# GRU and RK4 scan on eight cores: q as one reduction over PSUM columns, tanh parts on VectorE, squares on ScalarE, y on GpSimd

## The chip, the cores and the metric

One Trainium2 chip, all 8 cores (two dies of four), each with its own 8 of the 64 batch rows and no exchange between them. The metric is the device time in microseconds of the slowest core; the kernel before takes 478.76 us, the median of 3 runs (478.36 to 480.17). TensorE is called PE in the rows, VectorE DVE, ScalarE ACT, GpSimd POOL, SyncE SP.

## The reference

For each of T = 64 time steps: a GRU cell gives a hidden state h (512 wide), x1 = x + h is the drive of an oscillator layer, which takes one RK4 step, and the output is x1 + q.

```python
def cell(h, x):
    gi, gh = x @ W_ih + b_ih, h @ W_hh + b_hh
    r, z = sigmoid(i_r + h_r), sigmoid(i_z + h_z)
    n = tanh(i_n + r * h_n)
    return (1.0 - z) * n + z * h

def derivative(q, p, drive):
    dq = q - q ** 3 / 3.0 - p + drive + tanh(q) @ coupling.T + bias
    dp = EPSILON * (q + ALPHA - BETA * p)
# RK4 with DT = 0.01: derivative at (q, p), twice at half a step, once at a full
# step; q and p are the weighted sums, each clipped to +-20; h, q and p start
# from cond_2048 (64, 512); x is (64, 64, 512)
```

## The kernel before

Activations lie transposed: the 512 features are 4 blocks (K = 4) of 128 partitions, each with the core's 8 batch rows (B = 8), so that a state is a tile of 128 x 32. Weights are 128 x 128 blocks, stationary on TensorE; the activations stream past.

fp32 precision comes from fp16 pairs. `split_hi` (ScalarE) casts to fp16 with the sign turned; `split_lo` (VectorE, a multiply-add with an accumulator, L504, and so followed by a short accumulator read of its own) keeps the rest times 2^11. The moving operand of a block, `th16` or `h16`, has 40 columns: low part, high part, 24 zeros. A product is two matmuls (`products`, L250): low weights by 32 columns (high part, zeros), high weights by all 40. In PSUM the low and the high sums come to stand in different columns, the low ones 2^11 too large, and two reads on VectorE join them: one for low (times 2^-11), one for high.

A time step t has four RK4 stages s = 0 to 3. In each stage TensorE runs `coupling(t, s)` (L267): 32 products of `tanh(q)` with the coupling matrix, in two output halves (banks ps_rk0, ps_rk1), waiting for the high parts of tanh first and the low parts after them. Between the couplings it runs the GRU's gates of the next time step, u = t + 1: r behind stage 0, n behind stage 1, z behind stage 2; behind stage 3, in 36 steps, a piece of the projection x @ W_ih (`project`, L321).

The stage on the other engines. ScalarE (`tanh_half`, L413) writes tanh(q) of each half twice: as negated fp16 into `th16`, and as fp32 into PSUM (`ps_th`). VectorE makes the low fp16 part (`tanh_lo`, L576); `stage_part` (L596) and `stage_rest` (L601) make everything of the stage that isn't coupling (`rest`), from q squared, which GpSimd makes (`square`, L798). When a half's sums are done, `stage_low` (L607) and `stage_end` (L614) make q of the next stage, half by half: low 0, low 1, q 0, q 1. Stage 0 begins from q_raw, whose clipped copy is q 0 (`clip_q`, L580).

Around it: e is drive and bias of the step (`drive`, L620); y is q less the recovery variable's b, of each stage (`next_y`, L626 on VectorE from v, which GpSimd makes in `q_less_b`, L809); `stage_given` (L631) joins what a stage knows ahead of its own sums. On GpSimd stage 1's block is square, v, q_step = q1 - q0, q_step_e = q_step + e, store_out (L848 to L854). On ScalarE stage 1's block is the tanhs, r_tanh (which waits for r_sum), q_third from q_step_e, and in 12 steps a piece of half_x (L465 to L472); stage 2's tanhs stand behind it.

What sets the order: nothing but the text of each engine's block. Every engine runs its own list in order, and an instruction that waits for a semaphore holds up all behind it on that engine. VectorE's list is L706 to L772, ScalarE's L450 to L487, GpSimd's L829 to L873. In the first 48 steps VectorE has, once a step in stage 1, a piece to store or to split (`store_gi`, `split_x_lo`, L724 to L727): gi pieces in 36 of them, x pieces in 12.

Of the kernel before, what the change touches and what calls it, by code (L numbers as in the profile page):

```python
# [48 lines left out]
def gru_rk4_kernel(nc, x_in, cond_in, wih_in, whh_in, cpl_in, bih_in, bhh_in, bias_in, out):
# [18 lines left out]
    LO, HI, ZERO = slice(0, B), slice(B, 2 * B), slice(2 * B, W16)  # L68

    with ExitStack() as ctx:  # L70
# [3 lines left out]
        def bank(name):  # L74
            return ctx.enter_context(nc.psum_tensor(name, [P, 512], F32))
# [39 lines left out]
        sq, part, rest, low = sb("sq", [P, KB]), sb("part", [P, KB]), sb("rest", [P, KB]), sb("low", [P, KB])  # L115
# [4 lines left out]
        v = sb("v", [P, 3, KB])  # L120
# [101 lines left out]
        def _(sp):  # L222
# [26 lines left out]
        def _(pe):  # L249
# [100 lines left out]
            for k in range(K):  # L350
# [4 lines left out]
                first_gate(k, GATE, ps_gi[0], z_done)  # L355
# [20 lines left out]
        def _(act):  # L376
            def split_hi(dst, src, done):
                nc.scalar.activation(dst, src, ACT.Copy, scale=-1.0).then_inc(done, 1)
# [7 lines left out]
            def scale_x(c, k):  # L386
# [63 lines left out]
            for t in range(T):  # L450
# [4 lines left out]
                if u < T:  # L455
                    hidden_hi(u)
# [457 lines left out]
```

## Time and profile before

| | |
|---|---|
| median of 3 runs | 478.76 us (478.36 to 480.17) |
| profiled execution | 477.83 us |
| its span, slowest core (core 4) | 476.0 us |
| spans of the cores | 471.6 to 476.0 us |
| mean granted clock, die 0 / die 1 | 0.978 / 0.976 of full speed |
| busy: PE / DVE / ACT / POOL | 89% / 90% / 57% / 68% of the span |
| largest group, coupling matmuls | 8192 in two groups, 145.4 and 149.2 us busy, 177 and 180 ns each (they overlap) |
| tanh_lo and its like, 16 columns | 512, 169 ns each, and an accumulator read of 81 ns behind each |
| low reads / q reads, 16 columns | 171 / 168 ns each |
| squares on POOL | 256, 260 to 273 ns each |

Busy times of one engine's instructions overlap by some 0.05 to 0.1 us, so a share of 90% isn't an engine that is full. The first 35 us load and split the weights and project the first chunk; the 64 steps follow.

### The profile page before, as it was taken

Reading aid. Unit: us, or ns where it says so; the run is one execution under the profiler, and the core shown is the slowest. Engines: PE = TensorE matmul, PEld = TensorE weight load, DVE = VectorE, ACT = ScalarE, POOL = GpSimd, SP = SyncE. Lnnn points to the kernel's source line nnn. Section 1 sums busy time; section 2 is a strip of 40 time slices with the busy share of each in tenths; the row PEclk is TensorE's granted clock in tenths of the full one; section 3 lists DMA queues with packets and bytes.
Section 4 is the critical chain, followed back from the end, with each engine's and each line's share of the span. In section 5 each row is a group of like instructions: output and inputs, shape, how many; then the busy total and the mean of one; then the engine's idle time right before and its main releaser. Section 6 shows DMA issues by size and latency. Waiting matters only on the chain.

```text
span 476.0 us, 37670 instructions; the slowest of 8 cores (471.6 to 476.0 us)
## 1 busy us (share of the span) xinstructions
PE 421.3 (89%) x14720; PEld 402.5 (85%) x14720; DVE 427.9 (90%) x3966; ACT 269.1 (57%) x1822; POOL 324.8 (68%) x1348
## 2 busy tenths in 40 slices
PE   2739899998998899999899899999999889888985
PEld 1639899988998898998899889998998888888984
DVE  3699999998999999999899999999999999999996
ACT  4685566555555555655555556555555555555552
POOL 0107777776777777777677777777777777777774
PEclk9958999999999999999999999999999999999997
DMA  8960000000000000000000000000000000000000
GB/s 204 289 220 5 6 11 6 11 5 5 12 5 12 6 9 8 5 10 6 10 6 11 6 6 11 6 10 6 12 5 6 10 5 12 5 10 8 10 6 10
DMA packets 6803, 11.92 MB, mean 25 GB/s; under 512 B 1504, under 2 KB 3552, under 8 KB 6624
## 3 DMA queue, kind: packets, MB, share of 16 engines
q1 hardware_dynamic: 6624, 9.50, 7.0%
q8 instruction: 116, 1.90, 1.7%
q14 instruction: 63, 0.52, 0.3%
HBM read 8.45 MB, written 1.05 MB: 20 GB/s over the span
## 4 chain that ended last, share of the span: by engine, by line
PE 41%; DVE 37%; ACT 9%; issue 6%; SPq 3%; DMA 3%; POOL 0%; POOLq 0%; DVEq 0%
PE ps_rk L254 25%; PE ps_rz L254 11%; DVE th L508 6%; DVE low L493 5%; ACT th L416 4%; DVE part L497 4%; PE ps_n L254 3%; DVE rest L493 3%; DVE q L493 3%; DMA whh_raw<-whh_in 3%; ACT z_tanh L407 3%; DVE z_part L497 2%; DVE b_raw L493 2%; DVE y L493 2%; DVE n_reset L497 2%
## 5 line engine op out<-in xcount | busy, mean ns | idle before, releaser
L254 PE MATMUL ps_rk<-th,cpl_lo 128*128 128x32 f16 x4096 | 145.4, 177 | 29.3 <-ACT th L416 22.7
L254 PEld LDWEIGHTS ps_rk<-th,cpl_lo 128*128 128x128 f16 x4096 | 122.5, 96 | 41.3 <-ACT th L416 35.2
L254 PE MATMUL ps_rk<-th,cpl_hi 128*128 128x40 f16 x4096 | 149.2, 180 | 2.1 <-issue 1.9
L416 ACT ACTIVATE th<-q 128x16 f16<-128x16 f32 x384 | 79.6, 207 | 98.7 <-DVE q L493 92.9
L254 PEld LDWEIGHTS ps_rk<-th,cpl_hi 128*128 128x128 f16 x4096 | 126.3, 96 | 3.7 <-issue 2.5
L508 DVE CUSTOM_DVE_ANT_1 th<-ps_th,th 128x16 f16<-128x16 f32 x512 | 86.6, 169 | 11.9 <-ACT ps_th L418 2.1
L493 DVE SCALAR_TENSOR_TENSOR low<-ps_rk,rest 128x16 f32<-128x16 f32 x512 | 84.4, 171 | 12.3 <-PE ps_rk L254 6.3
L254 PE MATMUL ps_rz<-h,whh_lo 128*128 128x32 f16 x2032 | 72.4, 177 | 7.5 <-DVE gi L500 5.1
L254 PE MATMUL ps_rz<-h,whh_hi 128*128 128x40 f16 x2032 | 72.5, 179 | 1.2 <-issue 1.0
L802 POOL TENSOR_TENSOR sq<-q 128x32 f32<-128x32 f32 x192 | 50.0, 260 | 34.6 <-DVE q L493 31.7
L254 PEld LDWEIGHTS ps_rz<-h,whh_lo 128*128 128x128 f16 x2032 | 61.1, 96 | 8.6 <-issue 7.0
L418 ACT ACTIVATE ps_th<-q 128x16 f32<-128x16 f32 x384 | 64.2, 167 | 0.0
L254 PEld LDWEIGHTS ps_rz<-h,whh_hi 128*128 128x128 f16 x2032 | 60.9, 96 | 1.6 <-issue 1.5
L493 DVE SCALAR_TENSOR_TENSOR q<-ps_rk,low 128x16 f32<-128x16 f32 x384 | 55.4, 168 | 0.0
L508 DVE DVE_READ_ACCUMULATOR2_ANT unused_sums<- 128x1 f32 x612 | 49.8, 81 | 0.3 <-issue 0.2
L777 POOL TENSOR_TENSOR b_sum<-b_sum,b_term 128x32 f32<-128x32 f32 x126 | 33.4, 265 | 16.2 <-ACT b_term L421 11.2
L497 DVE SCALAR_TENSOR_TENSOR part<-sq,q 128x32 f32<-128x32 f32 x192 | 40.6, 211 | 0.2
L802 POOL TENSOR_TENSOR sq<-q_raw 128x32 f32<-128x32 f32 x64 | 17.5, 273 | 33.5 <-DMA h<-cond_in 17.6
L254 PE MATMUL ps_n<-h,whh_lo 128*128 128x32 f16 x1024 | 36.4, 177 | 1.6 <-DVE unused_sums L508 1.6
L407 ACT ACTIVATE r_tanh<-r_sum 128x32 f32<-128x32 f32 x64 | 14.7, 229 | 40.5 <-DVE r_sum L500 40.5
L254 PE MATMUL ps_n<-h,whh_hi 128*128 128x40 f16 x1024 | 36.7, 180 | 0.2 <-issue 0.2
L416 ACT ACTIVATE th<-q_raw 128x16 f16<-128x16 f32 x128 | 26.5, 207 | 14.5 <-DVE q_raw L493 14.5
(93 smaller groups left out, 980.8 us busy)
## 6 DMA issues: line engine op xcount, KB each, us to landing
wih_raw<-wih_in SPq DMA_DIRECT2D x8, 384.0 KB, 9.4
whh_raw<-whh_in SPq DMA_DIRECT2D x8, 384.0 KB, 11.6
x<-x_in SPq DMA_DIRECT2D x4, 256.0 KB, 12.5
cpl_raw<-cpl_in SPq DMA_DIRECT2D x4, 256.0 KB, 12.7
out<-x SPq DMA_DIRECT2D x16, 64.0 KB, 1.6
q<-cond_in SPq DMA_DIRECT2D x1, 16.0 KB, 9.3
q_raw<-cond_in SPq DMA_DIRECT2D x1, 16.0 KB, 9.3
h<-cond_in SPq DMA_DIRECT2D x1, 16.0 KB, 10.4
```

The lines of the kernel that those rows point to most:

```text
L254: return nc.tensor.matmul(ps[:, i * W16:(i + 1) * W16 - start], weights[:, k, w_cols:w_cols + P], v16[:, k, start:W16], start=first, stop= ...
L407: nc.scalar.activation(dst[:, :], src[:, :], ACT.Tanh, scale=scale).then_inc(done, 1)
L416: nc.scalar.activation(th16[:, blocks(a), HI], by_block(stage_input(s)[:, cols(a)]), ACT.Tanh, scale=-1.0).then_inc(th_hi_ready[a], 1)
L418: nc.scalar.activation(ps_th[a][:, 0:HB], stage_input(s)[:, cols(a)], ACT.Tanh).then_inc(th_ready[a], 1)
L493: nc.vector.scalar_tensor_tensor(out=dst, in0=a, scalar=c, in1=add, op0=ALU.mult, op1=op1).then_inc(done, 1)
L497: nc.vector.scalar_tensor_tensor(out=dst, in0=a, scalar=c, in1=factor, op0=ALU.add, op1=ALU.mult).then_inc(done, 1)
L508: return nc.vector.tensor_tensor_reduce(out=dst, in0=full, in1=minus_hi, scale=-SPLIT, scalar=0.0, op0=ALU.add, op1=ALU.add, accum_out=unu ...
L777: nc.gpsimd.tensor_tensor(dst, a, b_, ALU.add).then_inc(done, 1)
L802: nc.gpsimd.tensor_tensor(sq[:, :], src, src, ALU.mult).then_inc(sq_ready, 1)
```

## The change

- One scale. The coupling weights are multiplied by DT * 2^15, the tanh parts by a factor of the stage (`TH_SCALE`), and q, e, b and all between are kept times `UNIT` = 2^30. High and low parts then have the same scale, and the sums need no factor.
- PSUM layout. Both halves' coupling sums and `rest` share a tensor of three banks, `ps_chain`. The output of a coupling matmul goes to five groups of 8 columns that stand 100 columns apart (`th_sums`). `stage_rest` writes `rest` into the middle bank, 100 columns from the nearest sums, and a half's q is one `tensor_reduce` over three columns, 100 apart: rest, low sums, high sums (`to_sum`, `stage_end`). `stage_low` goes.
- tanh parts. ScalarE writes the fp32 tanh alone (`tanh`); VectorE makes the high part from it (`tanh_hi`) and the low part with a plain multiply-subtract, without accumulator read (`tanh_lo`). Each stage on VectorE begins with `tanh_parts`: hi 0, hi 1, something between, lo 0, lo 1. `store_gi` and `split_x_lo` stand behind them.
- Squares move to ScalarE, behind the two tanhs (`stage_begins`).
- y moves to GpSimd: y = q - b_next (`stage_y`), b_next = b + KAPPA * y of the stage before (`stage_b`), and KAPPA * y is a ScalarE copy (`y_kappa`). v and `next_y` go.
- The output adds an unscaled copy of q (`q_out`, ScalarE). In setup two of three loads of cond_in become ScalarE copies of h. One bank for projection pieces instead of two.

The core of the diff:

```diff
+UNIT = 2.0 ** 30
+CPL_SCALE = DT * 2.0 ** 15
+TH_SCALE = tuple(2.0 ** 15 * dt / DT for dt in STAGE_DT)
+STRIDE = 100
+SUMS_0, SUMS_1 = 12, 1024
+REST_0, REST_1 = SUMS_0 + 5 * STRIDE, SUMS_1 - STRIDE
...
+            def tanh(t, s, a):
                 i = 4 * t + s
-                act.wait_ge(q_ready[a], i) if i else act.wait_ge(cond_loaded, 48)
-                nc.scalar.activation(th16[:, blocks(a), HI], by_block(stage_input(s)[:, cols(a)]), ACT.Tanh,
-                                     scale=-1.0).then_inc(th_hi_ready[a], 1)
-                nc.scalar.activation(ps_th[a][:, 0:HB], stage_input(s)[:, cols(a)], ACT.Tanh).then_inc(th_ready[a], 1)
+                act.wait_ge(q_ready[a], i) if i else act.wait_ge(q_loaded, 2)
+                nc.scalar.activation(ps_th[a][:, 0:HB], stage_input(s)[:, cols(a)], ACT.Tanh, scale=1 / UNIT).then_inc(th_ready[a], 1)
+            def square(s):
+                nc.scalar.activation(sq[:, :], stage_input(s), ACT.Square, scale=1 / UNIT).then_inc(sq_ready, 1)
...
                 if u < T:
                     hidden_hi(u)
+                if t > 0:
+                    act.wait_ge(clip_ready, t)
+                    times(q_out[:, :], q[:, 0, :], 1 / UNIT, q_out_ready)
...
-                if u < T:
-                    act.wait_ge(y_ready[0], t + 1)
+                act.wait_ge(y_ready[0], t + 1)
+                times(y_kappa[:, 0, :], y[:, 0, :], KAPPA, y_kappa_ready[0])
+                if u < T:
                     times(b_term[:, 0, :], y[:, 0, :], B_Y0, b_term_ready[0])
-                tanh_half(t, 1, 0)
-                tanh_half(t, 1, 1)
+                stage_begins(t, 1)
                 if u < T:
                     gate_tanh(u, r_tanh, r_sum, r_sum_ready, r_ready, 0.5)
+                act.wait_ge(y_ready[1], t + 1)
+                times(y_kappa[:, 1, :], y[:, 1, :], KAPPA, y_kappa_ready[1])
                 act.wait_ge(q_step_e_ready, t + 1)
                 times(q_third[:, 0, :], q_step_e[:, :], 1.0 / 3, q_third_ready)
                 for c, k in half_x_block_of(t):
                     scale_x(c, k)
-                tanh_half(t, 2, 0)
-                tanh_half(t, 2, 1)
+                stage_begins(t, 2)
...
+            def tanh_hi(t, s, a):
+                dve.wait_ge(th_ready[a], 4 * t + s + 1)
+                nc.vector.tensor_scalar(th16[:, blocks(a), TH_HI], by_block(ps_th[a][:, 0:HB]), TH_SCALE[s], None,
+                                        op0=ALU.mult).then_inc(th_hi_ready[a], 1)
...
             def stage_end(t, s, a):
                 i = 4 * t + s
-                dve.wait_ge(low_ready[a], i + 1)
+                dve.wait_ge(rk_done[a], i + 1)
+                if a == 0:
+                    dve.wait_ge(rest_ready, i + 1)
                 dst = q[:, s + 1, cols(a)] if s < 3 else q_raw[:, cols(a)]
-                fma(by_block(dst), sums(ps_rk[a], HALF_K, HI), STAGE_DT[s], by_block(low[:, cols(a)]), q_ready[a])
+                nc.vector.tensor_reduce(dst, to_sum(a), axis=mybir.AxisListType.X, op=ALU.add).then_inc(q_ready[a], 1)
...
+                if t > 0:
+                    tanh_parts(t, 0, lambda: clip_q(t))
                 drive(t)
                 if t > 0:
-                    clip_q(t)
-                    tanh_lo(t, 0, 0)
+                    cube(t)
                 own_e(t)
-                if t > 0:
-                    tanh_lo(t, 0, 1)
-                    cube(t)
-                stage_rest(t, 0)
                 if u < T:
                     hidden_lo(u)
-                stage_ends(t, 0)
+                stage_rest(t, 0)
+                stage_end(t, 0, 0)
+                stage_end(t, 0, 1)
-                stage_given(t, 1)
+                tanh_parts(t, 1, lambda: stage_given(t, 1))
+                stage_part(t, 1)
                 for g in piece_of(t - 1):
                     store_gi(g)
                 for c, k in x_block_of(t):
                     split_x_lo(c, k)
-                tanh_lo(t, 1, 0)
-                stage_part(t, 1)
-                tanh_lo(t, 1, 1)
                 if u < T:
                     gate_r_low(u)
                 stage_rest(t, 1)
                 if u < T:
                     gate_r_sum(u)
-                next_y(t, 1)
-                stage_ends(t, 1)
+                stage_end(t, 1, 0)
+                stage_end(t, 1, 1)
...
+            def stage_b(t, s):
+                pool.wait_ge(y_kappa_ready[s - 1], t + 1)
+                add(b_next[:, s - 1, :], b[:, :], y_kappa[:, s - 1, :], b_next_ready[s - 1])
+            def stage_y(t, s):
+                pool.wait_ge(q_ready[1], 4 * t + s)
+                pool.wait_ge(b_next_ready[s - 1], t + 1)
+                subtract(y[:, s, :], q[:, s, :], b_next[:, s - 1, :], y_ready[s])
...
-                square(t, 1)
-                q_less_b(t, 1)
+                stage_y(t, 1)
                 subtract(q_step[:, :], q[:, 1, :], q[:, 0, :], q_step_ready)
+                stage_b(t, 2)
                 pool.wait_ge(q_step_ready, t + 1)
                 add(q_step_e[:, :], q_step[:, :], e[:, :], q_step_e_ready)
                 if t > 0:
                     store_out(t - 1)
```

In stage 3 VectorE's new order is hi 0, hi 1, b_raw, lo 0, lo 1, part, given, z_low, rest, z_sum, q 0, z_part, q 1, h; before, it was low 0, z_part, low 1, q 0, h, q 1 at the end. On GpSimd h - n now stands ahead of the clamp of b.

## Rows read from the trace of the kernel before

**Rows 1.** The page: busy time (share, instructions), and the chain by engine.
```profile
PE 421.3 (89%) x14720; PEld 402.5 (85%) x14720; DVE 427.9 (90%) x3966; ACT 269.1 (57%) x1822; POOL 324.8 (68%) x1348
...
PE 41%; DVE 37%; ACT 9%; issue 6%; SPq 3%; DMA 3%; POOL 0%; POOLq 0%; DVEq 0%
```

**Rows 2.** Timeline, ScalarE, two casts of h: start us, us, engine line op.
```profile
42.94 0.21 ACT L403 ACTIVATE h<-h 128x32 f16<-128x32 f32 x1
...
460.46 0.21 ACT L403 ACTIVATE h<-h 128x32 f16<-128x32 f32 x1
```

**Rows 3.** Timeline of the step from 200.70 us, stages 0 to 3.
```profile
200.70 0.58 PE L254 MATMUL ps_rk<-th,cpl_lo 128*128 128x32 f16 x16
...
201.59 0.30 DVE L493 SCALAR_TENSOR_TENSOR low<-ps_rk,rest 128x16 f32<-128x16 f32 x2
...
202.01 0.21 ACT L416 ACTIVATE th<-q 128x16 f16<-128x16 f32 x1 [0.56 <-DVE q L493]
...
202.12 0.28 DVE L500 TENSOR_TENSOR gi<-ps_gi,gi_part 128x128 f32<-128x128 f32 x1
...
202.33 0.55 PE L254 MATMUL ps_rk<-th,cpl_lo 128*128 128x32 f16 x16
...
202.70 0.18 DVE L493 SCALAR_TENSOR_TENSOR r_low<-ps_rz,gi 128x32 f32<-128x32 f32 x1
...
202.91 0.19 DVE L500 TENSOR_TENSOR r_sum<-ps_rz,r_low 128x32 f32<-128x32 f32 x1
...
203.13 0.23 ACT L407 ACTIVATE r_tanh<-r_sum 128x32 f32<-128x32 f32 x1 [0.63 <-DVE r_sum L500]
...
203.27 0.21 ACT L421 ACTIVATE q_third<-q_step_e 128x32 f32<-128x32 f32 x1
...
203.62 0.22 ACT L416 ACTIVATE th<-q 128x16 f16<-128x16 f32 x1
...
203.95 0.55 PE L254 MATMUL ps_rk<-th,cpl_lo 128*128 128x32 f16 x16
...
205.57 0.57 PE L254 MATMUL ps_rk<-th,cpl_lo 128*128 128x32 f16 x16
```

**Rows 4.** Timeline of the same step's end, up to the next step.
```profile
206.20 0.19 DVE L500 TENSOR_TENSOR z_sum<-ps_rz,z_low 128x32 f32<-128x32 f32 x1
...
206.43 0.23 ACT L407 ACTIVATE z_tanh<-z_sum 128x32 f32<-128x32 f32 x1 [0.49 <-DVE z_sum L500]
...
206.56 0.21 ACT L421 ACTIVATE b_drift<-b 128x32 f32<-128x32 f32 x1
...
206.69 0.19 DVE L497 SCALAR_TENSOR_TENSOR z_part<-z_tanh,h_minus_n 128x32 f32<-128x32 f32 x1
...
206.79 0.17 DVE L493 SCALAR_TENSOR_TENSOR low<-ps_rk,rest 128x16 f32<-128x16 f32 x1
...
206.85 0.25 POOL L777 TENSOR_TENSOR r_drift<-b_drift,half_x 128x32 f32<-128x32 f32 x1 [0.37 <-ACT b_drift L421]
...
207.08 0.22 ACT L416 ACTIVATE th<-q_raw 128x16 f16<-128x16 f32 x1 [0.19 <-DVE q_raw L493]
...
207.35 0.32 PE L254 MATMUL ps_rk<-th,cpl_lo 128*128 128x32 f16 x6
```

**Rows 5.** Busy time of two stretches: us, each engine's, PEclk, DMA share, GB/s.
```profile
36.00:460.46 424.46, 395.24 (x14163) 379.66 (x14160) 393.30 (x3778) 241.10 (x1734) 313.12 (x1300) 1.00 0.03 8
467.20:475.80 8.60, 4.00 (x125) 3.56 (x121) 5.09 (x45) 1.88 (x14) 3.27 (x14) 0.67 0.04 10
```

**Rows 6.** Groups by form, 60 to 470 us: busy us, mean ns, idle before.
```profile
L418 ACT ACTIVATE ps_th<-q 128x16 f32<-128x16 f32 x358 | 59.8, 167 | 0.0
...
L500 DVE TENSOR_TENSOR z_sum<-ps_rz,z_low 128x32 f32<-128x32 f32 x60 | 11.4, 190 | 0.0
...
L500 DVE TENSOR_TENSOR gi<-ps_gi,gi_part 128x128 f32<-128x128 f32 x36 | 10.2, 282 | 0.0
```

**Rows 7.** Timeline, ScalarE, start of the kernel: the table load.
```profile
0.74 1.28 ACT L384 ACT_TABLE_LOAD   x1 [0.74 <-PEq L909]
```

More of the change, by code:

```diff
@@ L114, in gru_rk4_kernel @@
         th16 = sb("th16", [P, K, W16], F16)
-        sq, part, rest, low = sb("sq", [P, KB]), sb("part", [P, KB]), sb("rest", [P, KB]), sb("low", [P, KB])
+        sq, part = sb("sq", [P, KB]), sb("part", [P, KB])
+        q_out = sb("q_out", [P, KB])
         b = sb("b", [P, KB])
@@ L119, in gru_rk4_kernel @@
         y = sb("y", [P, 3, KB])
-        v = sb("v", [P, 3, KB])
+        y_kappa = sb("y_kappa", [P, 2, KB])
+        b_next = sb("b_next", [P, 2, KB])
         given_base = sb("given_base", [P, 4, KB])
@@ L257, in coupling_blocks @@
             def coupling_blocks(w, ks, out_half, first=False, last=False):
+                weights, is_hi = w
+                groups = slice(0, 5) if is_hi else slice(1, 5)
+                moving = slice(0, W16) if is_hi else slice(0, 4 * B)
                 mm = None
@@ L262, in coupling_blocks @@
                         m = out_half * HALF_K + i
-                        mm = products(ps_rk[out_half], i, w, m * P, th16, k, first and i == 0 and k == ks[0],
-                                      last and i == HALF_K - 1 and k == ks[-1])
+                        mm = nc.tensor.matmul(th_sums(out_half)[:, groups, i * B:(i + 1) * B], weights[:, k, m * P:(m + 1) * P],
+                                              th16[:, k, moving].rearrange("p (g b) -> p g b", b=B),
+                                              start=first and i == 0 and k == ks[0],
+                                              stop=last and i == HALF_K - 1 and k == ks[-1], skip_group_check=True)
                 return mm
@@ L376, in _, with split_hi @@
         def _(act):
[L377 to L378 removed]
+            def split_hi(dst, src, done, scale=-1.0):
+                nc.scalar.activation(dst, src, ACT.Copy, scale=scale).then_inc(done, 1)
             def split_x_hi(c, k):
@@ L487, in _ @@
                     old_b(u)
+            act.wait_ge(clip_ready, T)
+            times(q_out[:, :], q[:, 0, :], 1 / UNIT, q_out_ready)
         @block.vector
@@ L602, in stage_rest, with stage_end @@
                 dve.wait_ge(part_ready, 4 * t + s + 1)
-                if t + s == 0:
-                    dve.wait_ge(e_own_ready, 1)
-                fma(rest[:, :], part[:, :], -CUBE[s], e_own[:, :] if s == 0 else given[:, s, :], rest_ready)
-            def stage_low(t, s, a):
+                dve.wait_ge(*((given_ready, 3 * t + s) if s else (e_own_ready, t + 1)))
+                fma(rest(), by_half(part[:, :]), -CUBE[s], by_half(e_own[:, :] if s == 0 else given[:, s, :]), rest_ready)
+            def stage_end(t, s, a):
                 i = 4 * t + s
@@ L641, in stage_given @@
                     dve.wait_ge(q_sum_ready, t + 1)
-                    nc.vector.scalar_tensor_tensor(out=given[:, 3, :], in0=y[:, 2, :], scalar=-HALF * 2 * KAPPA / BETA / 3,
-                                                   in1=q_sum[:, :], op0=ALU.mult, op1=ALU.add)
+                    fma(given[:, 3, :], y[:, 2, :], -HALF * 2 * KAPPA / BETA / 3, q_sum[:, :], given_ready)
             def end_b(t):
@@ L676, in _ @@
             hidden_lo(0)
-            cube(0)
             for i in range(2 * K):
```

166 lines of the change are left out of this document (78 added, 88 removed).

## The prediction

> **What bounds the kernel now.** I read the page's busy shares first: TensorE 89%, VectorE 90% [rows 1], so neither alone is the bound, and the chain that ended last is shared by both (41% and 37%) [rows 1]. Next the length of a step. From the hidden-state cast at 42.94 us to the one at 460.46 us lie 61 time steps [rows 2], 6.84 us each; an undisturbed one, from the first coupling matmul at 200.70 to the one at 207.35, takes 6.65 us [rows 3, 4]. The 0.2 us between them comes from single steps that are longer for idle time put down to "issue"; the granted clock is 1.00 over the whole stretch [rows 5], so it isn't the clock.
>
> Then one step in order of time. TensorE starts the couplings of stages 0, 1, 2, 3 at 200.70, 202.33, 203.95 and 205.57 [rows 3]: 1.63 us apart, which is coupling (0.8) plus gate (0.8) back to back. In stages 0 to 2 the gate hides the way from one stage's sums to the next stage's tanh parts, with little to spare: the tanh at 202.01 is done at 202.23 and its matmul starts at 202.33. After stage 3 nothing hides it: z_sum 206.20, z_tanh 206.43, z_part 206.69, low 206.79, tanh 207.08, matmul 207.35 [rows 4]. So a step is three PE-bound stages of 1.63 us, 0.63 us from stage 3's first matmul to z_sum, 0.49 to z_part and 0.66 from z_part to the next step's first matmul.
>
> **The end of a stage on VectorE.** Four reads (two low, two q) become two reductions. A reduction reads 3x16 = 48 elements. The trace has no reduction; by the 128x32 and 128x128 sums (190 and 282 ns) [rows 6] a column costs about 1 ns, so I take 0.20 us and a slot of 0.12 us in the queue (neighbours of 32 columns issue about 0.10 apart: z_part 206.69, low 206.79). Bounds: 0.17 us, as the 16-column ones do, and 0.3 us. The Trainium skill (VectorE: DVE Perf Modes, Rules for kernel authors) calls tensor_reduce the slowest VectorE operation, at one element per cycle, to be avoided on a hot path. By the column price above, 32 more columns cost 0.03 us an instruction; followed to the letter, the rule would keep low and q, the step's end at 0.66 us, and the sum below 8 us higher.
>
> After the last matmul of a coupling there now follow: one reduction instead of low, q and q. Against that, the fp16 tanh part no longer leaves ScalarE directly: ScalarE writes the fp32 tanh (167 ns [rows 6]), VectorE multiplies it to fp16 (0.17, as other 16-column reads), then TensorE: one hop more, some 0.04 + 0.17.
>
> **Stage 3 to the next step.** VectorE's order is now reduce 0, z_part, reduce 1, h, hi 0. The tanh of half 0 is ready meanwhile. From z_part: 0.10 to reduce 1, 0.12 to h, 0.11 to hi 0, 0.17 for it, 0.04 to TensorE: 0.54 us in place of 0.66. Half 1's part comes 0.20 later and is wanted 0.2 after the first matmul, just in time. Up to z_sum, stage 3 has the same number of slots behind it but starts them 0.2 us sooner with two more in front; I get z_sum 0.63 us after the first matmul again. Gain: 0.12 us a step.
>
> **Stage 0.** drive, cube and own_e now stand behind both tanh parts, so rest ends 1.00 us after the first matmul, a little later than the last sums are there (the reads of low run from 201.59 to 201.89 [rows 3]). Reductions at 1.03 and 1.15, tanh 0 at 1.27, hi 0 at 1.47, TensorE 1.67 instead of 1.63: loss 0.04. Squares move from GpSimd (0.25 long, and a hop of 0.08) to the third place on ScalarE (two slots behind q, 0.21 long): about as early, and VectorE has five slots ahead of what wants them. Costs nothing. The two added ScalarE copies in stage 0 (q_out, y_kappa 0) run while ScalarE is idle (0.56 us of idle before the tanh at 202.01) [rows 3].
>
> **Stage 1, where the change adds a wait.** This decides. GpSimd's add b_next(2) waits for y_kappa(1) of ScalarE. ScalarE has y_kappa(1) behind r_tanh, which waits for r_sum. Queued behind b_next(2) on GpSimd is q_step_e; and ScalarE, still ahead of the tanh of stage 2, waits for q_step_e to make q_third. Before, q_step_e depended on nothing of this kind: q_third ran at 203.27, right behind r_tanh at 203.13, and ended before the tanh of stage 2 at 203.62 was wanted [rows 3]. Now, from the end of r_sum (E):
> r_tanh +0.03; y_kappa +0.14, 0.21 long; hop to GpSimd 0.08 (b_drift ends 206.77, r_drift 206.85) [rows 4]; b_next starts at E+0.46; q_step_e 0.21 to 0.25 later and 0.25 long, to E+0.92; hop 0.05; q_third, and the tanh one slot (0.12) behind it, at E+1.09; 0.17 long, 0.03, hi 0 0.16, 0.05: TensorE at E+1.50.
> E itself: before it is 203.10, 2.40 us after the step's first matmul. In the new order hi 0 at 1.47, then hi 1, given, lo 0, lo 1, part: r_low at 2.09, but store_gi or split_x_lo (0.21 of queue) now stands right in front of it, where before it filled a gap at 202.12 ahead of the tanh parts [rows 3]: 2.30. rest and r_sum are two slots on, E = 2.70; without a piece to store 2.49. So stage 2 starts 4.20 us after stage 0 (3.99 without a piece), before 3.25: 0.95 (0.74) later. Of this 0.04 is stage 0's. GpSimd's and ScalarE's followers (y 2, b sums, q_sum, n_gate) have again the same distance to stage 2's start as before or less, so nothing else comes late; half_x pieces stand between q_third and the tanh and now add their 0.25 us, which used to be hidden.
>
> **Sum.** With 0.12 back at the step's end: +0.83 us in the 47 steps with a piece, +0.62 in the last 15, +0.25 in the 12 with half_x: 39.0 + 9.3 + 3.0 = 51.3 us. TensorE now has 0.9 us of slack a step, in which some of its issue gaps vanish (0.2 us a step today): I take 3 us off. Setup loses two small DMAs and gains two ScalarE copies, the last step a ScalarE copy ahead of the last add (0.3 us): nothing that shows. 51.3 - 3 = 48. The profiled execution took 477.83 us (span 476.0), so 526; the median of the three runs is 0.9 above it: 526.5.
>
> **Bounds.** r_sum can't end earlier than the gate's last matmul allows: 0.16 (16 matmuls issue in 0.40 us and last 0.55 to 0.58) + 0.03 + 0.18 + 0.03 + 0.19 (r_low and r_sum [rows 3]) = 0.6 us after stage 1's start (1.67), E = 2.3. This gives 0.95 - 0.40 - 0.12 = +0.43 a step, +27 us: 505. Above: reductions of 0.3 us add 0.1 at stages 0 and 3, and waits of 0.05 at two hops more: 0.3 x 62 = 18 us: 545.
>
> **The rivals.**
> (a) The loop is hidden: E+1.50 falls inside TensorE's work. For it speaks only that ScalarE is 57% busy [rows 1]; against it that E is at best 2.3, so TensorE would have to be busy until 3.8, and its gate ends at 3.3. Then only the 0.12 (and up to 0.2) at each step's end counts: -8 to -12 us, 469 us, faster. This decides if r_sum would end before 1.75 us. Chance 0.03.
> (b) r_tanh comes early, the loop costs only its floor or less: 490 to 505. Chance 0.07.
> (c) The strided output of the coupling matmuls (five groups of 8 columns, 100 apart) is slower, or the clock falls since TensorE idles 0.9 of 7.5 us. No row has such an output. The clock fell to a mean of 0.67 only at the end, with TensorE busy 4.0 of 8.6 us [rows 5]; it would stay busy over 80%. At half clock a group of 16 wide matmuls takes 0.13 us more; 14 of these less the slack is 1 us a step, 585 us. Chance 0.06.
> (d) Square needs another table than Tanh. The one table load of the trace takes 1.28 us [rows 7]; two for each of 256 stages would be 655 us: about 1180 us. Copy, Identity and Tanh alternate today without one. The Trainium skill (ScalarE: Activation LUTs, Table sets: the hidden batching unit) has cheap functions in every set as filler. Chance 0.02.
> (e) The forecast: 0.82.
>
> **How the numbers follow.** 526 us; range 505 to 545, which holds most of (e). About 0.5% is what a measurement of this kernel can tell from no change; faster by more than that is (a), 0.03; within it 0.01; slower 0.96.
>
> **What would show it.** In the profile after, a long wait of the stage 2 tanh (ScalarE) whose releaser is no longer VectorE's q, but ScalarE held at q_third for GpSimd's q_step_e; GpSimd's b_next(2) waiting for y_kappa; TensorE idle about 0.9 us before stage 2's coupling and hardly elsewhere; r_sum ending 2.5 to 2.7 us after the step's first matmul; reductions of about 0.20 us; z_part to matmul 0.54 us; steps of 7.3 to 7.5 us. Wrong would be: TensorE's stages 1.63 us apart as today, or matmuls that issue further apart than 25 ns.

## The result, and the profile after

The changed kernel takes 546.99 us (median of 8 runs, 546.16 to 547.77) against 479.03 us (8 runs, 478.36 to 481.19) of the kernel before: a ratio of 1.141, interval 1.139 to 1.143, 68 us slower. The forecast was 526.5 us, range 505 to 545: the right direction and 48 of 68 us.

| | before | after |
|---|---|---|
| profiled execution / its span | 477.83 / 476.0 us | 546.6 / 544.8 us |
| busy PE / DVE / ACT / POOL | 89 / 90 / 57 / 68% | 80 / 79 / 52 / 53% |
| mean time step | 6.84 us [rows 2] | 7.93 us |

Every engine is busy for a smaller share than before, so no engine has become the bound by its work. From the page of the changed kernel: the busy row, the chain by engine (both answer to [rows 1]), the costliest matmul group with its idle time and releaser, the reduction, and GpSimd's b_next.

```profile
PE 433.7 (80%) x14720; PEld 405.7 (74%) x14720; DVE 432.1 (79%) x3322; ACT 283.4 (52%) x1760; POOL 290.9 (53%) x1220
...
DVE 29%; POOL 26%; issue 20%; ACT 10%; PE 9%; SPq 3%; DMA 3%; POOLq 0%; DVEq 0%
...
L302 PE MATMUL ps_chain<-th,cpl_lo 128*128 128x32 f16 x4096 | 144.9, 178 | 90.0 <-DVE th L631 82.5
...
L672 DVE TENSOR_REDUCE q<-ps_chain 128x16 f32<-128x48 f32 x384 | 69.2, 204 | 14.0 <-PE ps_chain L302 1.9
...
L807 POOL TENSOR_TENSOR b_next<-b,y_kappa 128x32 f32<-128x32 f32 x128 | 32.1, 251 | 66.3 <-ACT y_kappa L469 66.1
```

GpSimd had no part in the chain before; now it has 26%. TensorE idles 90 us ahead of the first coupling matmuls of a stage, and GpSimd 66 us ahead of b_next, for y_kappa. The timeline of one step of the changed kernel shows where that is (start us, us, engine, line, operation), from the first matmul at 260.27; it answers to [rows 3].

```profile
260.27 0.57 PE L302 MATMUL ps_chain<-th,cpl_lo 128*128 128x32 f16 x16 [0.26 <-DVE th L631]
...
260.83 0.18 DVE L546 SCALAR_TENSOR_TENSOR e_own<-q,e 128x32 f32<-128x32 f32 x1
...
261.11 0.20 DVE L546 SCALAR_TENSOR_TENSOR ps_chain<-part,e_own 128x32 f32<-128x32 f32 x1
...
261.42 0.32 DVE L672 TENSOR_REDUCE q<-ps_chain 128x16 f32<-128x48 f32 x2
...
262.11 0.57 PE L302 MATMUL ps_chain<-th,cpl_lo 128*128 128x32 f16 x16
...
262.93 0.19 DVE L553 TENSOR_TENSOR r_sum<-ps_rz,r_low 128x32 f32<-128x32 f32 x1
...
263.16 0.23 ACT L448 ACTIVATE r_tanh<-r_sum 128x32 f32<-128x32 f32 x1 [1.05 <-DVE r_sum L553]
...
263.29 0.21 ACT L469 ACTIVATE y_kappa<-y 128x32 f32<-128x32 f32 x1
...
263.58 0.25 POOL L807 TENSOR_TENSOR b_next<-b,y_kappa 128x32 f32<-128x32 f32 x1 [1.09 <-ACT y_kappa L469]
263.79 0.25 POOL L807 TENSOR_TENSOR q_step_e<-q_step,e 128x32 f32<-128x32 f32 x1
...
264.07 0.23 ACT L469 ACTIVATE q_third<-q_step_e 128x32 f32<-128x32 f32 x1 [0.57 <-POOL q_step_e L807]
...
264.21 0.27 ACT L457 ACTIVATE ps_th<-q 128x16 f32<-128x16 f32 x2
...
264.64 0.56 PE L302 MATMUL ps_chain<-th,cpl_lo 128*128 128x32 f16 x16 [0.76 <-DVE th L631]
...
266.26 0.55 PE L302 MATMUL ps_chain<-th,cpl_lo 128*128 128x32 f16 x16
```

Read it from r_sum downwards: r_tanh, y_kappa, b_next, q_step_e, q_third, the tanh of stage 2, TensorE 0.76 us late. Each waits for the one above it, by its data or because it stands behind it in its engine's list, and the engine changes from VectorE to ScalarE, GpSimd, ScalarE, VectorE and TensorE. The end of the same step answers to [rows 4].

```profile
267.05 0.18 DVE L553 TENSOR_TENSOR z_sum<-ps_rz,z_low 128x32 f32<-128x32 f32 x1
...
267.27 0.23 ACT L448 ACTIVATE z_tanh<-z_sum 128x32 f32<-128x32 f32 x1 [0.91 <-DVE z_sum L553]
...
267.53 0.19 DVE L550 SCALAR_TENSOR_TENSOR z_part<-z_tanh,h_minus_n 128x32 f32<-128x32 f32 x1
...
268.14 0.57 PE L302 MATMUL ps_chain<-th,cpl_lo 128*128 128x32 f16 x16 [0.26 <-DVE th L631]
```

The step is 7.87 us: 1.84 from stage 0 to stage 1, 2.53 to stage 2, 1.62 to stage 3, and 1.88 to the next step. Below, "the four intervals" are these, taken from the first coupling matmul of a stage to that of the next, as medians over 52 to 63 steps of a run's timeline:

| kernel | four intervals, us | sum | run, us | own before, us |
|---|---|---|---|---|
| before | 1.63, 1.62, 1.62, 1.79 | 6.66 | 479.03 | |
| after | 1.84, 2.53, 1.62, 1.89 | 7.88 | 546.99 | 479.03 |
| q_step_e first | 1.84, 1.86, 1.62, 1.88 | 7.20 | 506.59 | 478.95 |
| y_kappa first | 1.84, 1.74, 1.62, 1.88 | 7.08 | 499.85 | 478.95 |
| before, with the loop | 1.63, 2.12, 1.63, 1.79 | 7.17 | 508.28 | 478.95 |
| stage 0's order | 1.80, 2.47, 1.62, 1.88 | 7.77 | 541.21 | 478.95 |
| stage 3's order | 1.83, 2.54, 1.62, 1.61 | 7.60 | 529.48 | 478.06 |
| pieces first | 1.84, 2.34, 1.62, 1.88 | 7.68 | 537.29 | 478.06 |
| longer loop | 1.84, 2.74, 1.62, 1.88 | 8.08 | 562.07 | 478.06 |
| all orders | 1.80, 1.62, 1.61, 1.61 | 6.64 | 476.32 | 478.06 |
| all orders, e_own ahead | 1.73, 1.62, 1.61, 1.61 | 6.57 | 471.00 | 474.65 |
| the same, squares back | 1.73, 1.65, 1.63, 1.66 | 6.67 | 476.56 | 474.65 |
| before, stage 3's order | 1.63, 1.62, 1.62, 1.84 | 6.71 | 478.03 | 474.65 |
| before, smaller reorder | 1.63, 1.62, 1.62, 1.72 | 6.59 | 477.25 | 478.60 |

"Own before" is the kernel before, run on the same chip among the same runs; chips differ by up to 4.4 us, so a run is to be held against it. The changed kernel itself was run on the first chip alone, so where a run is compared with its 546.99 us below, some us can be the chip's; the intervals don't have this flaw.

### The profile page after: what moved, and what is told of

It reads as the page before. It is cut to its first block, busy times and chain, and to the rows that moved or that the text cites. A ratio compares the mean times of both kernels' runs of the same rounds, so it can differ in the third digit from the quotient of the medians.

```text
span 544.8 us, 37283 instructions; the slowest of 8 cores (542.7 to 544.8 us)
## 1 busy us (share of the span) xinstructions
PE 433.7 (80%) x14720; PEld 405.7 (74%) x14720; DVE 432.1 (79%) x3322; ACT 283.4 (52%) x1760; POOL 290.9 (53%) x1220
## 4 chain that ended last, share of the span: by engine, by line
DVE 29%; POOL 26%; issue 20%; ACT 10%; PE 9%; SPq 3%; DMA 3%; POOLq 0%; DVEq 0%
PE ps_chain L302 9%; POOL given_base L807 6%; POOL y L810 6%; DVE th L631 6%; POOL b_next L807 5%; DVE q L672 4%; ACT ps_th L457 3%; POOL b_sum L807 3%; ACT z_tanh L448 3%; ACT q_third L469 3%; DMA cpl_raw<-cpl_in 3%; POOL q_step_e L807 3%; DVE ps_chain L546 3%; POOL q_step L810 2%; DVE z_part L550 2%
## 5 line engine op out<-in xcount | busy, mean ns | idle before, releaser
L302 PE MATMUL ps_chain<-th,cpl_lo 128*128 128x32 f16 x4096 | 144.9, 178 | 90.0 <-DVE th L631 82.5
L302 PEld LDWEIGHTS ps_chain<-th,cpl_lo 128*128 128x128 f16 x4096 | 120.5, 96 | 113.8 <-DVE th L631 109.9
L302 PE MATMUL ps_chain<-th,cpl_hi 128*128 128x40 f16 x4096 | 144.8, 181 | 0.0
L631 DVE TENSOR_SCALAR th<-ps_th 128x16 f16<-128x16 f32 x512 | 80.2, 173 | 76.1 <-ACT ps_th L457 61.4
L302 PEld LDWEIGHTS ps_chain<-th,cpl_hi 128*128 128x128 f16 x4096 | 123.1, 97 | 0.0
L672 DVE TENSOR_REDUCE q<-ps_chain 128x16 f32<-128x48 f32 x384 | 69.2, 204 | 14.0 <-PE ps_chain L302 1.9
L807 POOL TENSOR_TENSOR b_next<-b,y_kappa 128x32 f32<-128x32 f32 x128 | 32.1, 251 | 66.3 <-ACT y_kappa L469 66.1
L546 DVE SCALAR_TENSOR_TENSOR th<-ps_th,th 128x16 f16<-128x16 f32 x512 | 63.5, 165 | 0.0
L461 ACT ACTIVATE sq<-q 128x32 f32<-128x32 f32 x192 | 40.8, 213 | 0.0
L546 DVE SCALAR_TENSOR_TENSOR ps_chain<-part,given 128x32 f32<-128x32 f32 x192 | 37.9, 197 | 0.6 <-DVE given L546 0.2
```

The lines of the kernel that those rows point to most:

```text
L302: mm = nc.tensor.matmul(th_sums(out_half)[:, groups, i * B:(i + 1) * B], weights[:, k, m * P:(m + 1) * P], th16[:, k, moving].rearrange("p ...
L461: nc.scalar.activation(sq[:, :], stage_input(s), ACT.Square, scale=1 / UNIT).then_inc(sq_ready, 1)
L546: nc.vector.scalar_tensor_tensor(out=dst, in0=a, scalar=c, in1=add, op0=ALU.mult, op1=op1).then_inc(done, 1)
L631: nc.vector.tensor_scalar(th16[:, blocks(a), TH_HI], by_block(ps_th[a][:, 0:HB]), TH_SCALE[s], None, op0=ALU.mult).then_inc(th_hi_ready[a], 1)
L672: nc.vector.tensor_reduce(dst, to_sum(a), axis=mybir.AxisListType.X, op=ALU.add).then_inc(q_ready[a], 1)
L807: nc.gpsimd.tensor_tensor(dst, a, b_, ALU.add).then_inc(done, 1)
```

## The experiments

The theory, L: the added waits close a loop over three engines in stage 1, and it sets stage 2's start. The rival, H: the tanh parts' extra hop over VectorE and the squares on ScalarE hold every stage up.

**Cut the loop on GpSimd.**

```diff
-                stage_b(t, 2)
                 pool.wait_ge(q_step_ready, t + 1)
                 add(q_step_e[:, :], q_step[:, :], e[:, :], q_step_e_ready)
+                stage_b(t, 2)
```

> The changed kernel with one line moved on GpSimd: q_step_e goes ahead of b_next(2), which waits for y_kappa(1). Theory L (the loop r_tanh, y_kappa, b_next, q_step_e, q_third, tanh of stage 2 sets stage 2's start): stage 1 to stage 2 falls from 2.53 us to about 1.69 us (reduction of half 0 about 1.0 us after stage 1's first matmul, and 0.69 from there to TensorE), 0.84 us in each of 62 steps, and the half_x pieces are hidden again (3 us): 547 - 55 = 491 us. Theory H (the extra hop of the tanh parts over VectorE and the squares on ScalarE hold each stage up): no more than 5 us off 547.

Measured: 506.59 us, 40 us off. Interval stage 1 to 2: 2.53 to 1.86, others unchanged. H, which allowed 5 us, is out as the main cause. But 15 us more were expected, and the timeline (same columns) says why:

```profile
265.75 0.19 DVE L553 TENSOR_TENSOR r_sum<-ps_rz,r_low 128x32 f32<-128x32 f32 x1
...
265.98 0.23 ACT L448 ACTIVATE r_tanh<-r_sum 128x32 f32<-128x32 f32 x1 [1.19 <-DVE r_sum L553]
266.11 0.21 ACT L469 ACTIVATE y_kappa<-y 128x32 f32<-128x32 f32 x1
266.23 0.21 ACT L469 ACTIVATE q_third<-q_step_e 128x32 f32<-128x32 f32 x1
266.35 0.27 ACT L457 ACTIVATE ps_th<-q 128x16 f32<-128x16 f32 x2
```

With GpSimd out of the way the tanh still stands three places behind r_tanh, and so 0.60 us behind r_sum's start. The expectation had let it start when q was there. r_sum is late enough that ScalarE's list alone is a bound.

**Cut it on ScalarE instead.**

```diff
-                if u < T:
-                    gate_tanh(u, r_tanh, r_sum, r_sum_ready, r_ready, 0.5)
                 act.wait_ge(y_ready[1], t + 1)
                 times(y_kappa[:, 1, :], y[:, 1, :], KAPPA, y_kappa_ready[1])
+                if u < T:
+                    gate_tanh(u, r_tanh, r_sum, r_sum_ready, r_ready, 0.5)
```

> The changed kernel with the loop cut at another place: on ScalarE y_kappa(1) goes ahead of r_tanh, GpSimd's order stays. y(1) ends about 2.02 us after the step's first matmul, r_sum at 2.85, so b_next and q_step_e run before r_tanh is through. Theory L: as with q_step_e moved, 491 us, 488 to 496. If b_next's own place on GpSimd were the cost (a wait in the middle of the list), it would stay above 510. Theory H: 542 to 547.

Measured: 499.85 us; the interval is 1.74, 0.12 less than with the other cut: the one place less in ScalarE's list. b_next kept its place on GpSimd, in front of q_step_e, and costs nothing there once y_kappa no longer waits for r_tanh. 491 was again too low, for the reason above.

**The loop alone, in the kernel before.**

```diff
...
+                act.wait_ge(y_ready[1], t + 1)
+                times(y_kappa[:, :], y[:, 1, :], KAPPA, y_kappa_ready)
                 act.wait_ge(q_step_e_ready, t + 1)
...
+                pool.wait_ge(y_kappa_ready, t + 1)
+                add(b_next[:, :], b[:, :], y_kappa[:, :], b_next_ready)
                 pool.wait_ge(q_step_ready, t + 1)
                 add(q_step_e[:, :], q_step[:, :], e[:, :], q_step_e_ready)
```

> The kernel before with the loop alone added: a ScalarE copy KAPPA * y(1) behind r_tanh, and a GpSimd add b + that copy ahead of q_step_e; their results are used by nothing, all else is as before. r_sum ends 2.40 us after the step's first matmul; by the loop the tanh of stage 2 comes 1.09 later and TensorE 0.27 behind it: 3.76 in place of 3.25 us. Theory L: 0.51 x 62 + 3 (half_x) = +35, 514 us. Theory H: 479 to 482, since the two instructions find idle time on both engines.

Measured: 508.28 us, 29 us slower than its before (ratio 1.060, 1.055 to 1.065), from one copy and one add whose results nobody reads, on engines that are busy 57% and 68% of the time. The interval is 2.12; 2.13 follows from the expectation's 3.76 less 1.63. Its timeline:

```profile
265.74 0.19 DVE L504 TENSOR_TENSOR r_sum<-ps_rz,r_low 128x32 f32<-128x32 f32 x1
...
265.97 0.23 ACT L409 ACTIVATE r_tanh<-r_sum 128x32 f32<-128x32 f32 x1 [0.63 <-DVE r_sum L504]
266.10 0.21 ACT L423 ACTIVATE y_kappa<-y 128x32 f32<-128x32 f32 x1
266.39 0.25 POOL L781 TENSOR_TENSOR b_next<-b,y_kappa 128x32 f32<-128x32 f32 x1 [0.72 <-ACT y_kappa L423]
266.60 0.25 POOL L781 TENSOR_TENSOR q_step_e<-q_step,e 128x32 f32<-128x32 f32 x1
...
267.28 0.58 PE L256 MATMUL ps_rk<-th,cpl_lo 128*128 128x32 f16 x16 [0.34 <-ACT th L418]
```

**The loop longer by one add.** store_out goes between b_next and q_step_e on GpSimd:

```diff
                 stage_b(t, 2)
+                if t > 0:
+                    store_out(t - 1)
                 pool.wait_ge(q_step_ready, t + 1)
                 add(q_step_e[:, :], q_step[:, :], e[:, :], q_step_e_ready)
-                if t > 0:
-                    store_out(t - 1)
```

> The changed kernel with the loop made longer by one GpSimd add: q_step_e goes behind store_out too. Theory L: every step 0.21 us longer, 0.21 x 62 = 13, 560 us. Theory H: 547, since GpSimd is idle half of the time.

Measured: 562.07 us, 15 us more, the interval 2.74 instead of 2.53. A GpSimd slot in the loop costs its full 0.21 us in every step.

**r_sum sooner.** store_gi and split_x_lo go ahead of `tanh_parts(t, 1, ...)`.

> The changed kernel with the pieces (store_gi, split_x_lo) ahead of stage 1's tanh parts, in the gap in which VectorE waits for ScalarE, as they stood before the change. r_sum ends 0.21 us sooner in 48 steps. Theory L (r_sum sets the loop): 10 us less, 537 us. If the loop hung on y(1) or on q instead of r_sum: 547.

Measured: 537.29 us, 9.7 less; the interval 2.34, 0.19 less. r_sum is what the loop hangs on.

**The two intervals that the forecast missed.** Stage 0's order on VectorE:

```diff
                 if t > 0:
-                    tanh_parts(t, 0, lambda: clip_q(t))
+                    tanh_hi(t, 0, 0)
                 drive(t)
                 if t > 0:
+                    tanh_hi(t, 0, 1)
+                    clip_q(t)
+                    tanh_lo(t, 0, 0)
+                    tanh_lo(t, 0, 1)
+                if t > 0:
                     cube(t)
                 own_e(t)
+                stage_rest(t, 0)
                 if u < T:
                     hidden_lo(u)
-                stage_rest(t, 0)
```

> The changed kernel with VectorE's order of stage 0 changed: e stands between the two high tanh parts, where VectorE waits for ScalarE anyway, and the hidden state's low part goes behind rest. Theory Q (the first reduction waits for rest, which is late for its place in the queue): rest ends 0.83 instead of 1.04 us after the first matmul, stage 0 to stage 1 falls from 1.84 to 1.65 us: 0.19 x 63 = 12, 535 us. If the reduction itself or the bank it reads held stage 1 up, no change: 547.

Measured: 541.21 us, 5.8 less, half of what was expected. The interval falls to 1.80 only, as rest still waits for e_own. This run also shows stage 1 to 2 at 2.47.

Stage 3's order:

```diff
-                tanh_parts(t, 3, lambda: end_b(t) if u < T else None)
-                stage_part(t, 3)
-                stage_given(t, 3)
+                tanh_hi(t, 3, 0)
+                stage_given(t, 3)
+                tanh_hi(t, 3, 1)
+                if u < T:
+                    end_b(t)
+                tanh_lo(t, 3, 0)
+                tanh_lo(t, 3, 1)
                 if u < T:
                     gate_z_low(u)
-                stage_rest(t, 3)
+                stage_part(t, 3)
                 if u < T:
                     gate_z_sum(u)
+                stage_rest(t, 3)
```

> The changed kernel with VectorE's order of stage 3 changed: given between the two high tanh parts, z_low ahead of part and z_sum ahead of rest. z_sum then ends about 0.36 us sooner, z_part is at 0.90 us after stage 3's first matmul instead of 1.27; then the reduction of half 0, which waits for TensorE (at 1.03), sets the end: 1.70 us from stage 3 to the next step instead of 1.88: 0.18 x 62 = 11, 536 us. If the two-wait instructions, not their order, cost the 0.16 us by which z_sum missed the forecast, less than 5 us.

Measured: 529.48 us, 17.5 less, with the interval at 1.61 instead of 1.89: more than expected, as the first reduction runs 0.89 us after stage 3's first matmul (267.45 and 266.56 in its timeline), not 1.03. It was taken to wait for TensorE; even at 0.89 it comes 0.11 behind rest's end (267.34). z_sum runs at 267.00, 0.44 us after the first matmul instead of 0.79. So order is enough to take given, part and rest, and whatever they cost, off its way; that each of them costs more than a plain place isn't ruled out by this run.

**All orders together** (both cuts, the pieces first, stage 0's and stage 3's orders).

> All orders together in the changed kernel: q_step_e ahead of b_next(2), y_kappa(1) ahead of r_tanh, stage 0's and stage 3's orders, the pieces ahead of stage 1's tanh parts. By the single terms a step is 1.63 x 3 (TensorE bound) + 1.48 to 1.70 for stage 3 and the way to the next step: 6.37 to 6.59 us, against 6.65 before and 7.87 changed: 461 to 475 us, faster than both. The rival: with the loop gone, the extra hop over VectorE is the next bound, and it stays at 479 us or above.

Measured: 476.32 us against 478.06, ratio 0.997 (0.995 to 0.998). That is below the rival's 479, but just outside the 461 to 475 that was expected. Three of the intervals are at TensorE's own length; stage 0 to 1 is not. Its first matmul is at 263.68, and:

```profile
264.13 0.24 DVE L546 SCALAR_TENSOR_TENSOR e_own<-q,e 128x32 f32<-128x32 f32 x1
...
264.48 0.20 DVE L546 SCALAR_TENSOR_TENSOR ps_chain<-part,e_own 128x32 f32<-128x32 f32 x1
...
264.78 0.32 DVE L672 TENSOR_REDUCE q<-ps_chain 128x16 f32<-128x48 f32 x2
```

rest starts 0.11 us behind e_own's end, and the reduction 0.10 behind rest's end (and right behind the accumulator read of hidden_lo). The next run moves e_own one place up:

```diff
+                dve.wait_ge(clip_ready, t) if t else dve.wait_ge(q_loaded, 1)
                 dve.wait_ge(e_ready, t + 1)
                 fma(e_own[:, :], q[:, 0, :], OWN[0], e[:, :], e_own_ready)
...
+                own_e(t)
                 if t > 0:
                     cube(t)
-                own_e(t)
```

> All orders together, and e_own ahead of stage 0's cube on VectorE. In the run without it stage 0 to stage 1 still takes 1.80 us, not the 1.63 of TensorE's own work: e_own is issued 0.45 after the step's first matmul and rest, which waits for it, at 0.80, the first reduction 0.10 behind rest's end, at 1.10. Theory Q (the chain e_own, rest, first reduction, 0.70 from there to TensorE, sets stage 1's start): e_own and rest come 0.12 sooner, stage 0 to 1 is 1.67, the step 6.51 us: 0.13 x 63 = 8, 468 us. If instead ScalarE's list or the banks hold it: 476.

Measured: 471.00 us against 474.65, ratio 0.992 (0.991 to 0.994): 3.7 us faster than the kernel before, which is the best of all. The interval is 1.73, half of the step that was expected. rest does start earlier, but the cube's part, which now stands right ahead of it, lasts 0.25 us (median) where it lasted 0.18.

**Does the change itself bring that, or the order?** The squares back on GpSimd, in this best order (constants of part and rest take the scale):

```diff
+            def pool_square(t, s):
+                pool.wait_ge(q_ready[1], 4 * t + s) if t or s else pool.wait_ge(q_loaded, 2)
+                src = q[:, s, :] if s else q_raw[:, :]
+                nc.gpsimd.tensor_tensor(sq[:, :], src, src, ALU.mult).then_inc(sq_ready, 1)
```

> As the best order of the changed kernel (e_own ahead), with the squares back on GpSimd at their places of before, ahead of y; factors are moved into the constants of part and rest. The prediction costed the move of the squares at nothing. If so: within 2 us of the run without it. If GpSimd's 0.21 us ahead of y(1), q_step_e and h - n matter (z_part waits for h - n, ScalarE for q_step_e): 3 to 10 us slower.

Measured: 476.56 us, 5.6 more than without, and slower than its before (1.004, 1.003 to 1.005). The move of the squares to ScalarE, which the prediction put at nothing, is worth 5.6 us once nothing else is in front: three of the intervals grow by 0.02 to 0.05. All the rest of the change (the one scale, the reductions, tanh parts, y) is, in this order, no faster than the old kernel. Whether the old kernel with nothing but its squares on ScalarE would gain as much was not run.

And the kernel before, with z_low and z_sum ahead in stage 3:

> The kernel before with three lines of VectorE's stage 3 moved: z_low ahead of the second low tanh part, z_sum right behind it, part and rest after. z_sum comes 0.21 us sooner, so z_part and all behind it: 1.58 instead of 1.79 us from stage 3 to the next step, 0.2 x 62 = 12, 466 us. Theory O (the reordered new kernel is faster than the one before by its order alone, and the reduction, the scale and the moved squares bring nothing): this one is at least as fast as the best order of the changed kernel. Theory N (the shorter end of a stage is worth something): this one stays above 472 us, since low, q and q still stand behind z_part.

Measured: 478.03 against 474.65, slower by 0.8%. z_sum did come 0.42 us after the first matmul, 0.21 sooner, but rest was late instead, and the first low waits for rest:

```profile
293.70 0.55 PE L254 MATMUL ps_rk<-th,cpl_lo 128*128 128x32 f16 x16
...
294.12 0.19 DVE L500 TENSOR_TENSOR z_sum<-ps_rz,z_low 128x32 f32<-128x32 f32 x1
...
294.53 0.19 DVE L493 SCALAR_TENSOR_TENSOR rest<-part,given 128x32 f32<-128x32 f32 x1
...
294.82 0.17 DVE L493 SCALAR_TENSOR_TENSOR low<-ps_rk,rest 128x16 f32<-128x16 f32 x1
...
295.59 0.58 PE L254 MATMUL ps_rk<-th,cpl_lo 128*128 128x32 f16 x16 [0.22 <-ACT th L416]
```

The smaller reorder leaves part where it was:

```diff
                 tanh_lo(t, 3, 0)
                 stage_part(t, 3)
-                tanh_lo(t, 3, 1)
                 if u < T:
                     gate_z_low(u)
-                stage_rest(t, 3)
+                tanh_lo(t, 3, 1)
                 if u < T:
                     gate_z_sum(u)
+                stage_rest(t, 3)
```

> The kernel before with the smallest change of order in stage 3: z_low ahead of the second low tanh part, z_sum ahead of rest; part keeps its place. In the run that also moved part back, z_sum came 0.21 us sooner, but rest ended at 1.02 us after stage 3's first matmul and the first read of low waited for it, so the end stayed at 1.84. Here rest ends at about 0.75, low 0 runs at 0.80, z_part at 0.90, and low, q, h, q follow: 1.58 from stage 3 to the next step instead of 1.79, 0.2 x 62 = 12, 465 us. Theory O (order alone gives what the best version of the new kernel has over the old): 2% below before, as fast as that or faster. Theory N (VectorE's four reads hold the end up whatever the order): 1.75 or more, less than 3 us gained.

Measured: 477.25 against 478.60, ratio 0.998 (0.995 to 1.000); the interval is 1.72, not 1.58. Between the two theories, nearer to N: with two lows and two q at a stage's end the old kernel closes stage 3 in 1.72, the new one in 1.61. That no other order of the old kernel does better wasn't tried.

## Why the prediction missed its range

**Right: the mechanism, its place and its price.** The interval from stage 1 to stage 2 was forecast as 4.20 - 1.67 = 2.53 us, and is 2.53. From r_sum's end (263.12) to TensorE (264.64) it is 1.52; the forecast had 1.50. The half_x pieces, hidden before, cost 0.28 us (steps of 8.16 beside 7.88), forecast 0.25. r_sum itself ends 2.85 us after the step's first matmul, where 2.70 was forecast; that is the next miss, carried on. The cuts, the loop in the old kernel and the longer loop bear it out. The reduction takes 204 ns, forecast 0.20. The Trainium skill (VectorE: DVE Perf Modes, Rules for kernel authors) calls tensor_reduce the slowest VectorE operation; the trace agrees as far as that one of them takes longer than one 16-column read (168 to 171 ns). But one takes the place of two reads, and its length is in none of the misses below. Strided output costs nothing: coupling matmuls last 178 and 181 ns, before 177 and 180. And Square needs no table of its own: the changed kernel has one table load, at 0.73 us, as before [rows 7].

**Wrong: stage 0, "TensorE 1.67 instead of 1.63: loss 0.04".** It is 1.84. The step had rest's end at 1.00 and the first reduction at 1.03. In the trace rest ends at 1.04 and the reduction starts at 1.15, and from its start to TensorE it is 0.69 us, not 0.64: 0.20 for it, 0.04, 0.17 for the tanh, 0.05, 0.17 for the fp16 part, 0.06. I had 0.03 for the reduction's wait for rest, where it is 0.11, and hops of 0.03 to 0.04, where they are 0.04 to 0.06. The interval was mis-sized by 0.17 us a step.

**Wrong: "Up to z_sum ... I get z_sum 0.63 us after the first matmul again."** It is 0.79. Two of the places in the queue take 0.18 us where a plain one takes some 0.10, and that is the 0.16. The first is given behind part: part lasts 0.26 us there, and 0.18 in stages 1 and 2. The second is rest behind z_low, as rest needs given, which stood only two places ahead and ended at 266.84.

```profile
266.44 0.25 POOL L810 TENSOR_TENSOR h_minus_n<-h,n_gate 128x32 f32<-128x32 f32 x1 [0.35 <-ACT n_gate L448]
266.48 0.26 DVE L550 SCALAR_TENSOR_TENSOR part<-sq,q 128x32 f32<-128x32 f32 x1
266.66 0.18 DVE L546 SCALAR_TENSOR_TENSOR given<-y,q_sum 128x32 f32<-128x32 f32 x1
...
266.76 0.18 DVE L546 SCALAR_TENSOR_TENSOR z_low<-ps_rz,gi 128x32 f32<-128x32 f32 x1
...
266.94 0.20 DVE L546 SCALAR_TENSOR_TENSOR ps_chain<-part,given 128x32 f32<-128x32 f32 x1
```

part starts just behind a GpSimd instruction, and the last section shows that this goes with the longer time. The new order takes it all back and more (1.61).

**Wrong: "0.54 us in place of 0.66" from z_part to TensorE.** It is 0.61: reduction to h takes 0.12 and h to the fp16 part 0.16, not 0.11. h is another VectorE instruction that starts just behind one of GpSimd, and lasts 0.24. Mis-sized by 0.07.

```profile
267.64 0.20 DVE L672 TENSOR_REDUCE q_raw<-ps_chain 128x16 f32<-128x48 f32 x1
...
267.70 0.25 POOL L807 TENSOR_TENSOR r_drift<-b_drift,half_x 128x32 f32<-128x32 f32 x1 [0.62 <-ACT b_drift L469]
267.76 0.24 DVE L546 SCALAR_TENSOR_TENSOR h<-z_part,n_gate 128x32 f32<-128x32 f32 x1
267.92 0.34 DVE L631 TENSOR_SCALAR th<-ps_th 128x16 f16<-128x16 f32 x2
```

Together 0.17 + 0.16 + 0.07 = 0.40 us a step, 0.40 x 62 = 25 us above the 51 of the sum. That is 76, and 68 came: the third miss has the other sign. I took 3 us off for issue gaps of TensorE that the new slack swallows. By the means it is some 9: the mean step before (6.84) was 0.19 us above the undisturbed 6.65 [rows 2 to 4], after it is 0.05 above its own (7.93, where 7.87, 7.68 and the half_x pieces weigh to 7.88). That they vanish into the slack is inferred from these means. So part of the closeness is luck: with this term right and the others as they were, the forecast would have been 6 us further off.

**The range.** Its upper end was built from a dearer reduction (0.1 us at two places) and two longer hops. What was dearer stood in no bound: VectorE waiting for its own results, at the reduction of stage 0 and at rest of stage 3 (0.08 us each); VectorE instructions that last longer behind the start of a GpSimd one (part in stage 3, 0.08, and h, 0.05); and hops of 0.04 to 0.06. Rival (b) had its floor from r_sum as early as the gate allows; the run with the pieces first goes that way (2.34), and gets 0.19 us of it.

**The forecast's own check list.** ScalarE is held at q_third for q_step_e (0.57 us), GpSimd at b_next for y_kappa (1.09), TensorE idles 0.76 ahead of stage 2: as told. Not as told: r_sum ending at "2.5 to 2.7 us" ends at 2.85; steps of "7.3 to 7.5 us" are 7.68 to 8.16; and TensorE, "hardly" idle elsewhere, idles 0.26 us ahead of stage 0 and starts stage 1 0.2 us late, which is the miss.

## What to carry to other kernels

Where every engine runs a list in order, look at an added wait for what stands behind it on both engines, and follow that until a loop closes: here an add with no reader of any urgency took the place in front of one that three engines waited for, and two unread instructions alone cost 29 us on engines busy 57% and 68% of the time. Then put into each chain the price of an engine's wait for its own last result (0.03 to 0.11 us here), and make the operands of the next critical instruction some 0.3 us ahead of it. And don't judge such a rewrite by its first order: the same operations in another order are 0.8% faster than the old kernel instead of 14% slower. Last, take such a gain apart before you credit it: here the squares alone hold more than all of it.

## What the runs showed of the hardware

A VectorE instruction that needs what VectorE has just made starts at very different distances from its end. rest behind e_own (260.83 + 0.18, 261.11), the reduction behind rest (261.11 + 0.20, 261.42) and rest behind given (266.66 + 0.18, 266.94): 0.10 to 0.11 us. h behind z_part (267.53 + 0.19, 267.76): 0.04. The first three have two semaphore waits each in the program, h has one. But two waits alone don't cost it. In stage 2 rest has its two waits as well, and starts 0.04 us behind part:

```profile
264.87 0.18 DVE L550 SCALAR_TENSOR_TENSOR part<-sq,q 128x32 f32<-128x32 f32 x1
...
265.09 0.20 DVE L546 SCALAR_TENSOR_TENSOR ps_chain<-part,given 128x32 f32<-128x32 f32 x1
```

rest waits for part first, then for e_own or given. In the changed kernel's trace and in that of the best order it starts at the least 0.034 us behind part where part ended last, and in the changed kernel 0.104 us behind e_own or given where these ended last. So the price goes with a second wait that comes true last, about 0.07 us. No run has the two waits exchanged, so it isn't tried apart.

A VectorE instruction lasts longer when it starts just behind one of GpSimd. Of the changed kernel's scalar_tensor_tensor instructions of 128x32 with both inputs and the output in SBUF (767 in 59 steps), the 235 that start 0.04 to 0.10 us after a GpSimd instruction last 0.24 to 0.26 us, and the 532 others 0.18 to 0.19. part of stages 0 and 3, given of stage 1 and h are of the first kind. That is seen side by side and not tried by a run of its own; but with stage 3's order, where part starts 0.14 us behind h_minus_n (266.89 and 266.75), it is back at 0.18.

The granted clock of the changed kernel is no longer full through the steps. Before it is 1.00 from 36 to 460 us [rows 5], though lower at both ends of the kernel: the prediction named the end alone, but from 23 to 40 us it is 0.50 as well. After, two steps of the same kind, by engine busy times, PEclk, DMA share and GB/s:

```profile
76.30:84.45 8.15, 6.78 (x232) 6.31 (x232) 6.45 (x52) 4.35 (x29) 4.53 (x19) 1.00 0.02 5
84.45:92.77 8.32, 7.17 (x231) 6.83 (x232) 6.44 (x52) 4.37 (x30) 4.53 (x19) 0.79 0.02 5
```

In the second one TensorE was for a part at the lower of its two levels (1.2 instead of 2.4 GHz), and it took 0.17 us longer. In these steps TensorE was busy for 83 to 86% of the time; before, for 93% of 36 to 460 us. Core 3 has nine such stretches between setup and the last steps, by this 0.17 an estimated 1.5 us in all, so rival (c) had the clock's sign right and next to no weight. Idle time ahead of stage 2 alone doesn't order the runs. In the profiled executions the mean clock of the cores is 0.97 to 0.98 before, in the best order, and also in the old kernel with the loop, which idles 0.34 us there. It is 0.95 to 0.96 in the changed kernel (0.76 us), 0.97 to 0.98 with stage 3's order (0.77), 0.96 with q_step_e first (0.09), and 0.90 to 0.93 with the longer loop (0.97). With stage 0's order (0.69) it is 0.90 to 0.92 in the profiled execution, but 0.95 to 0.97 in the three others, so that number isn't the kernel's own. What orders them stays open.
